# The second image's edge rows enter the band products as fp32 instead of as bf16 halves

**Trace summary.** One profiled execution on the slowest core, in us unless ns is written; L12 is line 12 of the kernel. 1 busy time (PEld: TensorE's weight loads), 2 busy tenths in 40 slices (PEclk: granted clock), 3 DMA queues, 4 the chain that ended last, 5 costly groups with the idle time before them and its releaser, 6 DMA issues.

```text
span 358.1 us, 3833 instructions; the slowest of 8 cores (350.3 to 358.1 us)
## 1 busy us (share of the span) xinstructions
PE 264.9 (74%) x1214; PEld 137.1 (38%) x1214; DVE 254.1 (71%) x479; ACT 161.9 (45%) x240; POOL 114.5 (32%) x137
## 2 busy tenths in 40 slices
PE   0046159999999899195999999999962818686960
PEld 0046135455555455032455555545521303232430
DVE  2766774695675486469889797795279899999440
ACT  2442553343431464034546356464236666655640
POOL 6766650023303614003041310410277264131240
PEclk9999999999999899767999999999996678798995
DMA  7988320679673429202363855739620065266894
GB/s 197 302 270 224 87 67 0 158 210 255 191 219 102 152 75 299 82 12 61 98 95 114 141 113 171 94 67 241 77 78 13 12 95 59 44 87 93 111 134 82
DMA packets 37008, 44.62 MB, mean 125 GB/s; under 512 B 7092, under 2 KB 36764, under 8 KB 36988
## 3 DMA queue, kind: packets, MB, share of 16 engines
q1 hardware_dynamic: 28668, 33.53, 32.3%
q0 software_dynamic: 8320, 10.84, 21.9%
HBM read 13.42 MB, written 19.27 MB: 91 GB/s over the span
## 4 chain that ended last, share of the span: by engine, by line
PE 43%; issue 17%; POOL 10%; DMA 9%; SPq 8%; DVE 8%; ACT 2%; POOLq 0%; ACTq 0%; DVEq 0%
PE ps_m L1309 27%; SPq L547 5%; PE ps_den L1210 4%; PE ps_num L1210 4%; DMA spare_x<-in_xT 4%; POOL xg L681 3%; POOL hl L681 3%; DMA hl<-sums 3%; PE ps_num L1278 2%; SPq L590 2%; POOL out_xT L715 2%; DVE ef L1019 2%; DVE sums L1142 1%; DMA xin<-in_xT 1%; PE ps_num L1194 1%
## 5 line engine op out<-in xcount | busy, mean ns | idle before, releaser
L1309 PE MATMUL ps_m<-hl,w 128*128 128x448 f16 (+1 forms) x378 | 81.0, 359 | 8.4 <-DVE w L1094 8.4
L547 POOL DMA_DIRECT2D sh<-hl x84 | 40.8, 495 | 100.7 <-PE ps_m L1309 91.5
L1309 PE MATMUL ps_m<-sh,w 128*128 128x448 f16 (+3 forms) x294 | 65.0, 362 | 2.2 <-ACT x1T L849 2.2
L1309 PEld LDWEIGHTS ps_m<-hl,w 128*128 128x128 f16 x378 | 37.3, 99 | 45.6 <-DVE w L1094 9.6
L849 ACT ACTIVATE x1T<-ps_m,yb 128x448 f32<-128x448 f32 x36 | 22.6, 633 | 53.9 <-PE ps_m L1309 48.1
L1309 PEld LDWEIGHTS ps_m<-sh,w 128*128 128x128 f16 (+1 forms) x294 | 28.7, 99 | 31.4 <-issue 3.9
L1106 DVE BATCH_NORM_STATS2 st<-x1T 128x6 f32<-128x448 f32 x36 | 22.4, 624 | 25.3 <-ACT x1T L849 25.2
L1210 PE MATMUL ps_den<-sums,cst 128*128 128x448 f32 x60 | 30.8, 597 | 11.0 <-DVE edge L1166 6.4
L1210 PE MATMUL ps_den<-hl,cst 128*128 128x448 f32 x24 | 15.0, 715 | 20.9 <-ACT wh L886 9.9
L1142 DVE TENSOR_TENSOR_SCAN sums<-xg 128x464 f32<-128x464 f32 x24 | 25.2, 1106 | 5.9 <-DMA hl<-sums 5.9
L1210 PE MATMUL ps_num<-sums,cst 128*128 128x448 f32 x60 | 29.2, 569 | 0.0
(11 more groups left out here) (173 smaller groups left out, 460.4 us busy)
## 6 DMA issues: line engine op xcount, KB each, us to landing
out_xT<-x1T SPq DMA_DIRECT2D x12, 672.0 KB, 4.3
xin<-in_xT SPq DMA_DIRECT2D x9, 672.0 KB, 6.1
sh<-hl SPq DMA_DIRECT2D x84, 56.0 KB, 2.4
out_xT<-wh POOLq DMA_DIRECT2D x5, 672.0 KB, 8.0
sums<-in_xT SPq DMA_DIRECT2D x4, 672.0 KB, 12.9
out_xT<-wcc POOLq DMA_DIRECT2D x4, 672.0 KB, 8.4
out_xT<-w POOLq DMA_DIRECT2D x4, 672.0 KB, 8.2
hl<-sums SPq DMA_DIRECT2D x3, 672.0 KB, 8.4
```

Of the source, the lines that this page charges most:

```text
L547: eng.dma_start(sh[row:row + EACH, SLOT[c], parts, 2:2 + CPX], hl[place:P:SHIFT_PERIOD, tiles, src_parts, a:a + CPX]).then_inc(ready[SLOT[ ...
L1309: last = nc.tensor.matmul(ps_m[m % 2][:, 0:CPX + e], w16[0:k_rows, i, f, wpart, n * P:(n + 1) * P], rhs, start=(t == 0), stop=(t == len(te ...
```

**Old kernel.**

| what | value |
|---|---|
| three runs | 359.56, 359.82, 361.81 us; median 359.82 |
| the profiled execution | 359.85 us; span of its slowest core (core 2) 358.1 us |
| spans and clocks of the cores | 350.3 to 358.1 us, granted TensorE clock 0.894 to 0.930 |
| busy share: PE, DVE, ACT, POOL | 74%, 71%, 45%, 32% |
| DVE scans, L1142 and L1150 | 24 + 24 recorded, 1106 ns each |
| DVE halves, L1166 | 12.3 us in 10 recorded, 1231 ns each |
| 275 to 338 us, busy: PE, DVE, ACT, POOL | 44.8, 57.0, 37.2, 20.7 us of 63 |
| granted clock, 275 to 285, 285 to 298, 298 to 338 us | 0.53, 0.74, 0.87 to 0.88 |

**Task.**

```python
s = box_sum(x, 2, 5)                      # window of 5 along W, zero-padded
num = box_sum(s * s, 3, 20)               # window of 20 along the channels
d = box_sum(box_sum(x * x, 2, 5), 3, 20)
denum = d * norm                          # norm: how many of the 5 taps lie inside
return nan_to_num(num / denum, nan=1.0)   # added to the layer's input
```

**Change tried.** For image 2 (`done >= CHUNKS`) VectorE's halves operation is dropped, TensorE waits for the edge copies themselves, and the edge product reads the 38 copied rows as fp32 with an fp32 edge matrix (`near0..2`, 3 x 128 columns more in the constants' table). The edge copies get four semaphores in place of two; from image 2 on the queue holds a chunk's copies back until the products of four chunks before have been made, since no halves operation tells it any more that a buffer is free. Image 1 is unchanged.

```diff
--- before.py
+++ after.py
@@ -112,6 +112,7 @@
                 edge[row:row + count] = part
                 edge[P // 2 + row:P // 2 + row + count] = part
         put(f"edge{m}", edge, 1)
+        put(f"near{m}", edge[:P // 2])
 
     w = np.r_[0:WINDOW_W // 2, W - WINDOW_W // 2:W]
     taps = np.minimum(w + WINDOW_W // 2, W - 1) - np.maximum(w - WINDOW_W // 2, 0) + 1
@@ -466,7 +467,7 @@
         s_qw = sem("square_sums_written")
         s_tap = sem("cut_windows_scaled")
         s_sq = sem("sums_squared")
-        s_e = [sem(f"edges_copied{b}") for b in range(2)]
+        s_e = [sem(f"edges_copied{b}") for b in range(4)]
         s_el = sem("edges_low_written")
         s_den = sem("den_ready")
         s_num = sem("num_ready")
@@ -635,12 +636,14 @@
                     if i == B:
                         sp.wait_ge(s_zero, 4 + 2 + 2)
 
-                    wait(sp, s_el, done - 1)
+                    wait(sp, s_el, min(done - 1, CHUNKS))
+                    if i == B:
+                        sp.wait_ge(s_num, KT * (done - 3))
                     sp.wait_ge(s_sq, done + 1)
                     sp.wait_ge(s_tap, done + 1)
                     for kt, first, count, row in EDGES:
                         sp.dma_start(buffer(done)[1][row:row + count, :, :],
-                                     buffer(done)[0][first:first + count, :, kt, :]).then_inc(s_e[done % 2], 16)
+                                     buffer(done)[0][first:first + count, :, kt, :]).then_inc(s_e[done % 4], 16)
                 elif what == "keep" and n == KT - 1:
 
                     sp.wait_ge(s_me, GM * i + KT * (c + 1))
@@ -1158,10 +1161,10 @@
                             cut[:, :, a:a + 2], cut[:, :, a:a + 2],
                             k("taps")[:, 2 * side:2 * side + 2].unsqueeze(1).to_broadcast([P, KT * ROWS, 2]), ALU.mult)
                     ins.then_inc(s_tap, 1)
-                elif what == "edge":
+                elif what == "edge" and i < B:
 
                     done = CHUNKS * (i - 1) + c
-                    dve.wait_ge(s_e[done % 2], 16 * len(EDGES) * (done // 2 + 1))
+                    dve.wait_ge(s_e[done % 4], 16 * len(EDGES) * (done // 4 + 1))
                     up, down = (buffer(done)[1][a:a + LOWROW, :, :].rearrange("p q n -> p (q n)") for a in (0, LOWROW))
                     nc.vector.tensor_tensor(high(down), up, high(up), ALU.subtract).then_inc(s_el, 1)
                 elif what == "tile":
@@ -1213,8 +1216,14 @@
             def near_channels(done, n, q):
 
                 edges = buffer(done)[1]
-                nc.tensor.matmul(bank(done, n, q), k16(f"edge{n}")[0:EDGE_K, :], windows(high(edges[0:EDGE_K, q, :])),
-                                 start=False, stop=True).then_inc(s_den if q else s_num, 1)
+                if done < CHUNKS:
+                    last = nc.tensor.matmul(bank(done, n, q), k16(f"edge{n}")[0:EDGE_K, :],
+                                            windows(high(edges[0:EDGE_K, q, :])), start=False, stop=True)
+                else:
+
+                    last = nc.tensor.matmul(bank(done, n, q), k(f"near{n}", EDGE_N), windows(edges[0:EDGE_N, q, :]),
+                                            start=False, stop=True)
+                last.then_inc(s_den if q else s_num, 1)
 
             pe.wait_ge(s_w, 16 * 2)
             branch(0, wh_in)
@@ -1323,7 +1332,10 @@
                             for q in (1, 0):
                                 own_channels(done, m, q)
 
-                        pe.wait_ge(s_el, done + 1)
+                        if i < B:
+                            pe.wait_ge(s_el, done + 1)
+                        else:
+                            pe.wait_ge(s_e[done % 4], 16 * len(EDGES) * (done // 4 + 1))
                     for q in (1, 0):
                         if done != CHUNKS or n >= EARLY:
                             own_channels(done, n, q)
```

**Effect.** Run time went up by 21.6%.

The changed kernel takes 437.86 us (median of four, 436.93 to 439.06) against 360.01 us, a ratio of 1.216 with a 95% interval of 1.2125 to 1.220. That is slower by 78 us. The profiled execution's slowest core spans 435.1 us; the other cores span 429.4 to 434.8 us, and over all four executions every core lies between 422.2 and 437.3 us.

A forecast was written before the change was run, and what follows sets the result against it. TensorE was to pace image 2's last stage: busy to about 290 us, then 18 tiles at 3.08 us to 345.5 us, against 346.4 us before, tail unchanged. About 1 us off plus a little for the clock gave 358.3 us, range 353.5 to 364.5.

The forecast's parts named there:

- VectorE's halves operation goes and its line gets shorter: Last stage, image 2: seven halves operations of 1.2 us and two waits removed, about 10 us off VectorE's line.
- TensorE becomes the pacer: Last stage, image 2: a chunk costs TensorE 9.2 us against 8.4 us for VectorE, which paced before.
- each fp32 edge product costs 0.77 us, a tile 3.08 us, and the last one ends near 345.5 us: Image 2's 42 edge products grow by 0.58 us each, 24 us in all; tiles take 3.08 us for 1.92.
- the 18 tiles from 290 us that were forecast: Last stage: TensorE busy to about 290 us, then 18 tiles at 3.08 us, ending at 345.5 us.
- the clock would "fall less often": Last stage: a little gain from a clock that falls less often, added to about 1 us off; no size given.
- The rival of the prediction, 366 us,: Last stage: TensorE not continuous, eight last tiles cost 24.6 us for about 18, half-clock restarts; slower by over 1%: chance 0.23.

**Why the prediction was wrong.**

The prediction was 358.3 us, 353.5 to 364.5 us, and about no change; the kernel takes 437.86 us, 1.216 times the time before (1.2125 to 1.220).

**The main cause.** The new edge product uses 38 of TensorE's 128 rows where the old one used 102. A stream in which every second product is over 38 rows left TensorE at 1.2 GHz (granted clock 0.50) from 285 to 425 us on every core; on the slowest one it was busy for 138.86 of 139 us. With the same fp32 product over all 128 rows, the added rows multiplied by zero, the clock came back by 284 us on every core and the kernel took 357.69 us (one execution); over 65 rows it took 361.0 us (six). It is the row count that costs the 78 us, not fp32.

**How the 78 us are made up.** Image 2 has 19 tiles of four products (numerator and denominator, each with its edge product) left from 286 us (128 rows) or 289 us (38 rows) on. Over 128 rows at the full clock a tile takes 4 x 0.752 = 3.01 us; at the half clock 4 x 1.493 = 5.97 us; with 38 rows in turns, as measured, 7.16 us. The clock is 19 x 2.96 = 56 us, the later weight loads at each change of size 19 x 1.19 = 23 us, 79 us together, against 80.2 us between the two kernels (437.86 less 357.69).

**That VectorE's halves operation goes and its line gets shorter: right, and of little weight.** It gave VectorE back about 9 us (busy 245.4 us for 254.1 us). In the changed kernel VectorE waits for TensorE's products (97 us of such waits in the last stage, the longest 6.5 us). Where the edge product was a bf16 one over 38 rows, with the low halves left out, the four cores that had the full clock for most of the stage spanned 344.7 to 349.8 us, against 350.3 to 358.1 us over all cores before.

**That TensorE becomes the pacer: right.** It is idle for 0.14 us of the 139 us from 286 us on.

**That each fp32 edge product costs 0.77 us, a tile 3.08 us, and the last one ends near 345.5 us: the step that failed.** The price was read from fp32 products over 128 rows at the full clock and carried over to one over 38, as if neither its cost nor the clock hung on the rows. Measured were 7.16 us a tile and a last product that ends at 424.8 us. For the padded product the step holds: 3.01 us a tile, the last product ends at 345.4 us, the kernel takes 357.69 us. That the end fits so closely is in part luck, since 19 tiles from 285.7 us with 2.6 us of pauses took the place of the 18 tiles from 290 us that were forecast. For 38 rows it is wrong twice. At the full clock, in the kernel whose idle time was filled with bf16 products first, a turn took 0.945 us and not 0.77, so 3.78 us a tile, 0.77 us more than 3.01; over 21 tiles that alone would be 16 us. And the clock wasn't there.

**That the clock would "fall less often" because the engine is busier: wrong.** This took being busy for what brings the clock. In the kernel started at the full clock by 45 bf16 products, one core lost it at about 291 us in the middle of the 38-row stream, after no pause longer than 1.30 us since 279 us, and the kernel took 433.4 us. With a bf16 product over 128 rows added behind each edge product, three cores lost it between 283 and 284 us, some 4 us after their first 38-row product and with no pause in between.

The Trainium skill says, in "TensorE: Matmul & The Clock Gate", section "What's actually happening", that the gate goes by how busy the engine has been and that sustained work gives 2.4 GHz. By that rule the clock would have come back near 284 us, as it did on the slowest cores of the kernel before and of the padded one. This trace disagrees: 139 us without a pause at 1.2 GHz. The measurement decides.

**The rival of the prediction, 366 us,** had half-clock restarts after pauses, each of them ending. It named the clock, but as a matter of pauses, and fell short by 72 us.

**Other explanations.** Type: refuted by the fp32 product over 128 rows. Load on the supply by fp32: refuted by the same run. Too little bf16 in the stream: refuted, since one bf16 product over 128 rows after each edge product gave 445.33 us at 0.50. The stops at each change of size: refuted as what takes the clock away, since with a product of 38 rows and 8 columns behind each padded one, which makes about as many such changes, the clock stayed at 1.00 and the kernel took 368.65 us; they cost 11 us. Nor do they keep it from coming back: with bf16 edge products over 38 rows one core won it near 293 us after 14 us of such changes. New waits and transfers: refuted by the padded run, which has them all.

**What stays open.** Only 38 and 65 rows were tried, so where between them the behaviour changes isn't shown. That it is a product's fit into half of the rows is argued from there. The page "TensorEngine Tiling (Array Packing)" of the Trainium skill, section "Tiling Modes", lists a configuration in which the array works as two tiles of 64 rows each. That would fit both runs, but no run here has 64 rows or shows which configuration a product used. With bf16 edge products over 38 rows, which take 0.48 us of each 2.27 us at the half clock, four cores had the clock back by 298 us; four others had it, lost it in a pause or just after one, and two of these won it back only after some 27 and 46 us, two not at all. In other executions it was other cores. With fp32 ones in the kernel started at the full clock, one core of the 32 in its four executions spanned 364.7 us at a mean clock of 0.971. So 38 rows make the loss likely rather than certain, and what decides between cores and executions isn't shown.

**What to carry to other kernels.**

When a change takes rows (K) away from a product, don't price it by its columns and type alone: if the count falls as here, from 102 to 38, pad it with zero rows, which made a product cheaper at the full clock too (0.75 us for 0.945); the padding was worth 77 us at 65 rows and 80 us at 128. A busy TensorE isn't a fast one; read the granted clock of the stretch beside the busy share, and look at whether the products before and after a clock change use the rows that yours will. And where idle VectorE time is bought with fp32 products, the trade here was about even at best (357.69 and 361.0 us against 359.1 us before).

**What the runs showed of the hardware that was not expected.**

- TensorE stayed at 1.2 GHz for 139 us while busy for 138.86 us, with every second product over 38 rows. With 128 rows it was at 2.4 GHz 3 to 10 us after the stage's first product, with 65 rows 3 to 20 us after it, depending on the core.
- It also lost a full clock in such a stream without a longer pause: near 291 us on one core of the kernel started at the full clock, and between 283 and 284 us on three cores of the kernel with bf16 products over 128 rows added. In the kernel started at the full clock one core of 32 seems to have kept it (364.7 us at a mean clock of 0.971; no trace).
- Changing between 38 and 128 rows costs 0.30 us a product at the half clock (1.79 for 1.49 us) and 0.19 us at the full one (0.945 for 0.752 us): the weights, which take equally long for 38 and 128 rows (310 ns a load in the changed kernel), are then loaded as their product starts and not 0.37 us ahead. The Trainium skill says in "TensorE: Matmul & The Clock Gate", section "LDWEIGHTS (loading the stationary operand)", that the load's time doesn't depend on the rows, and this trace agrees.
- Where the 38-row product was a bf16 one, two cores worked at the half clock for 27 and 46 us without a pause and then won the full clock back, near 326 and near 334 us.
- Between products over 65 and over 128 rows no such cost is seen: 0.75 us from start to start.
